# Where layer 0 of a four-layer expert FFN gets its deviations, when the weights are split, and who adds the residual

**Profiler page.** The page is one execution under the profiler, slowest core; times in us unless marked ns, Lnnn a source line. Parts: engine busy times, 40 slices in busy tenths (PEclk is TensorE's granted clock), DMA queues, the critical chain, the costliest instruction groups (busy, mean ns, idle before and its releaser), DMA issues. The chain is left out here.

```text
span 1378.5 us, 41462 instructions
## 1 busy us (share of the span) xinstructions
PE 1270.3 (92%) x15611; PEld 966.0 (70%) x15611; DVE 1203.2 (87%) x3492; ACT 1128.8 (82%) x1931; POOL 714.0 (52%) x559
## 2 busy tenths in 40 slices
PE   5898999999997689997889979999999999999998
PEld 3576778777776578954567657777777777776776
DVE  4799989999998678977899979998999999999986
ACT  3598999999996656766899968888888888888886
POOL 7276777777776864542334333344333344444343
PEclk9999999999998679999999999999999999999999
DMA  5985676676663279820000000000000000000000
GB/s 157 240 217 156 191 184 183 188 189 183 191 183 86 49 198 209 216 53 1 2 2 2 2 1 2 2 2 2 2 2 2 2 2 2 2 10 17 10 17 17
DMA packets 196269, 109.41 MB, mean 79 GB/s; under 512 B 89740, under 2 KB 194028, under 8 KB 196076
## 3 DMA queue, kind: packets, MB, share of 16 engines
q1 hardware_dynamic: 122032, 84.65, 22.1%
q10 hardware_dynamic: 74044, 22.17, 7.3%
HBM read 67.62 MB, written 39.03 MB: 77 GB/s over the span
## 5 line engine op out<-in xcount | busy, mean ns | idle before, releaser
L1649 POOL TENSOR_TENSOR gl<-gf,gh 128x1024 f16<-128x1024 f32 x128 | 290.6, 2270 | 461.7 <-ACT gh L1671 461.7
L1666 ACT ACTIVATE gf<-pair,b1c 128x512 f32<-128x512 f32 x512 | 329.5, 680 | 77.1 <-PE pair L1846 76.9
L1863 PE MATMUL pair<-w2p,gh 128*128 128x128 f16 x4096 | 356.9, 219 | 4.3 <-DVE hs L1745 2.6
L1863 PE MATMUL pair<-w2p,gl 128*128 128x128 f16 x2048 | 349.7, 219 | 0.0
L1846 PE MATMUL pair<-xh,w1p 128*128 128x512 f16 x1024 | 328.3, 382 | 7.3 <-DVE w1p L1046 7.3
L405 POOL TENSOR_TENSOR pl<-p,ph 128x1024 f16<-128x1024 f32 x128 | 273.1, 2134 | 116.0 <-ACT ph L462 115.9
L1863 PEld LDWEIGHTS pair<-w2p,gh 128*128 128x128 f16 x4096 | 317.5, 98 | 20.8 <-DVE hs L1745 3.1
L1671 ACT ACTIVATE gh<-gf 128x1024 f16<-128x1024 f32 x256 | 270.6, 1057 | 23.6 <-ACT gf L1666 0.4
L1731 DVE SCALAR_TENSOR_TENSOR gl<-gf,gh 128x1024 f16<-128x1024 f32 x128 | 164.0, 1281 | 42.0 <-ACT gh L1671 41.5
L1863 PEld LDWEIGHTS pair<-w2p,gl 128*128 128x128 f16 x2048 | 200.3, 98 | 0.0
L1846 PE MATMUL pair<-xl,w1p 128*128 128x512 f16 x512 | 195.7, 382 | 0.0
(11 more groups left out here) (252 smaller groups left out, 2458.0 us busy)
## 6 DMA issues: line engine op xcount, KB each, us to landing
KS<-k_parts_dram SPq DMA_DIRECT2D x64, 384.0 KB, 4.5
k_parts_dram<-kh SPq DMA_DIRECT2D x64, 256.0 KB, 3.3
cx<-in_ctx_dram ACTq DMA_DIRECT2D x30, 512.0 KB, 4.7
k_parts_dram<-kl SPq DMA_DIRECT2D x64, 128.0 KB, 3.6
w1p<-in_L_ffn_w_dram SPq DMA_DIRECT2D x8, 512.0 KB, 6.0
w2p<-in_L_ffn_w_dram SPq DMA_DIRECT2D x8, 512.0 KB, 8.0
QS<-q_parts_dram ACTq DMA_DIRECT2D x128, 24.0 KB
K<-k_parts_dram SPq DMA_DIRECT2D x8, 384.0 KB
```

Of the source, the lines that this page charges most:

```text
L1649: pool.tensor_tensor(gl[u.m2][:, 0:h, :], gf[u.m2][:, 0:h, :], gh[u.m2][:, 0:h, :], ALU.subtract).then_inc(d_loP, 1)
L1666: act.activation(gf[u.m2][:, c, :], hb[c][:, :], ACT.Gelu, scale=1.0 / WS, bias=b1c[:, u.step.expert(u.e), c]).then_inc(d_g, 1)
L1863: last = pe.matmul(yb[v.m2][:, t * D:(t + 1) * D], g[:, c, t * P:(t + 1) * P], w2p[:, le, part, c, :].rearrange("p a h -> p (a h)"), start ...
```

**Starting point.**

| | before |
|---|---|
| median of three runs | 1382.77 us |
| lowest and highest | 1380.51 and 1383.1 us |
| the profiled execution, its own time | 1380.24 us |
| its span in the trace | 1378.5 us |
| mean granted TensorE clock | 0.97 |
| busy: TensorE, VectorE, ScalarE, GpSimd | 1270.3 (92%), 1203.2 (87%), 1128.8 (82%), 714.0 (52%) us |

**Reference program.**

```python
x = x + xattn(layernorm(x), ctx)
x = x + attn(layernorm(x))
h = layernorm(x)
for l in range(4):
    logits = h @ rw[l] + rb[l]
    vals, idx = top_k(softmax(logits), 2); vals = vals / vals.sum()
    xhat = (h - mean(h)) * rsqrt(var(h) + 1e-5)
    g = gelu((xhat * ln_g[l, e] + ln_b[l, e]) @ w1[l, e] + b1[l, e])     # each expert e
    y = g @ w2[l, e] + b2[l, e]
    h = sum over the chosen e of val_e * (h + y)
x = x + h
```

**Modification.** For layer 0 the inverse deviation of `hs` is no longer measured on `hs`: with the variance v and inverse deviation r of the attention's sum, the variance of its layer norm is v·r·r, and `expert_scale` makes the second inverse deviation from that for many tiles at once. `normalise_first` makes layer 0's normalised tokens from `xs` directly. The first block's normalising, transposing and halving move into the attention's drain. The late tiles' deviations (24 to 31) move from the end of the drain into steps 1 and 2. One expert's weights are split in each of steps 1 to 12, and TensorE waits for each expert's split by itself, in the first block of each layer. `hs` of blocks 4 to 7 is written by VectorE in steps 2 to 5. In the last layer GpSimd adds the residual `xs` to `hs`.

```diff
+        SCALED = HEAD + 2 * RSTD_STEPS + 4
+        LATE_R = SCALED + NT - HEAD + RSTD_STEPS
+        LATE_SCALED = LATE_R + RSTD_STEPS + 3
+        def expert_scale(dve, own, base):
+            dve.wait_ge(e_ln, base)
+            dve.scalar_tensor_tensor(vE[:, own], mv3[:, own, 1], 1.0, rs3[:, own], ALU.mult, ALU.mult).then_inc(e_ln, 1)
+            dve.wait_ge(e_ln, base + 1)
+            dve.scalar_tensor_tensor(vE[:, own], vE[:, own], 1.0, rs3[:, own], ALU.mult, ALU.mult).then_inc(e_ln, 1)
+            dve.wait_ge(e_ln, base + 2)
+            inverse_deviation(dve, seed, rsE[:, own], rwE[:, own], rt3[:, own], vE[:, own], e_ln, base + 2)
+            dve.scalar_tensor_tensor(rrE[:, own], rs3[:, own], 1.0, rsE[:, own], ALU.mult, ALU.mult).then_inc(e_ln, 1)
+        def normalise_first(dve, n):
+            dve.wait_ge(e_ln, SCALED if 4 * n + 4 <= HEAD else LATE_SCALED)
+            wait(dve, d_xT, n)
+            for k in range(4):
+                t = 4 * n + k
+                dve.tensor_scalar(xc[:, k, :], xs[:, t, :], mv3[:, t, 0:1], rrE[:, t:t + 1],
+                                  ALU.subtract, ALU.mult).then_inc(d_x, 1)
+        def tokens_high(act, n):
+            act.wait_ge(d_xT, n + 1)
+            act.activation(xh[n % 2][:, :], bank[6][:, :], ACT.Copy).then_inc(d_xh, 1)
+        def tokens_low(dve, n):
+            dve.wait_ge(d_xh, n + 1)
+            dve.tensor_tensor(xl[n % 2][:, :], bank[6][:, :], xh[n % 2][:, :], ALU.subtract).then_inc(d_xl, 1)
 
...
-                                for t in range(8):
+                                for t in range(4):
...
                                 act.activation(warm[:, :], gain[:, 0:1], ACT.Gelu)
+                                for t in range(4, 8):
+                                    attended(act, t)
+                            if at == (NBLK, 1):
+                                tokens_high(act, 0)
                                 high_weights(act, 2)
-                            if at == (NBLK, 1):
-                                for t in range(8, 12):
-                                    attended(act, t)
...
+                            if at == (7, 3):
+                                expert_scale(dve, slice(0, HEAD), HEAD + RSTD_STEPS + 1)
                             if at == (NBLK, 0):
-                                dve.wait_ge(d_hs, 8)
-                                for k in range(8):
-                                    dve.bn_stats(st8[:, k, :], hs[:, k, :]).then_inc(d_ln, 1)
-                                dve.wait_ge(d_ln, 8)
-                                for k in range(8):
-                                    dve.bn_aggr(mv8[:, k // 4, k % 4, :], st8[:, k, :]).then_inc(d_ln, 1)
-                            if at == (NBLK, 1):
-                                flat = lambda r: r[:, :, :].rearrange("p i k -> p (i k)")
-                                dve.wait_ge(d_ln, 16)
-                                inverse_deviation(dve, seed, flat(rs8), flat(rw8), flat(rt8),
-                                                  mv8[:, :, :, 1].rearrange("p i k -> p (i k)"), d_ln, 16)
-                                for k in range(4):
-                                    dve.tensor_scalar(xc[:, k, :], hs[:, k, :], mv8[:, 0, k, 0:1], rs8[:, 0, k:k + 1],
-                                                      ALU.subtract, ALU.mult).then_inc(d_x, 1)
-                            if at in ((7, 3), (NBLK, 1)):
-                                le = (7, NBLK).index(at[0])
-                                dve.wait_ge(e_b1, le + 1)
-                                low_weights(dve, le)
-                    def attended_late():
-                        b = slice(HEAD, NT)
-                        done = HEAD + RSTD_STEPS + 1
-                        for t in range(HEAD, NT):
-                            dve.bn_aggr(mv3[:, t, :], st2[:, t, :]).then_inc(e_ln, 1)
-                        dve.wait_ge(e_ln, done + NT - HEAD)
-                        inverse_deviation(dve, seed, rs3[:, b], rw3[:, b], rt3[:, b], mv3[:, b, 1], e_ln, done + NT - HEAD)
-                        dve.scalar_tensor_tensor(nb3[:, b], mv3[:, b, 0], -1.0, rs3[:, b], ALU.mult, ALU.mult).then_inc(e_ln, 1)
+                                normalise_first(dve, 0)
+                                for le in range(2):
+                                    dve.wait_ge(e_b1, le + 1)
+                                    low_weights(dve, le)
+                            if at == (NBLK, 2):
+                                tokens_low(dve, 0)
                     blocks(step, prepare)(dve)
-                    dve.wait_ge(c_st, 2 * NT)
-                    attended_late()
...
+                            if at == (NBLK, 1):
+                                pe.wait_ge(d_x, 4)
+                                pe.wait_ge(c_oc, NT)
+                                for k in range(4):
+                                    last = pe.transpose(bank[6][:, k * P:(k + 1) * P], xc[:, k, :], ident[:, :])
+                                last.then_inc(d_xT, 1)
...
-                        if splits and split and e in split_units:
-                            split(eng, 2 * cur.n + (E - 2 + split_units.index(e)))
+                        if split and cur and 1 <= cur.n <= LE - E and e == split_unit:
+                            split(eng, E - 1 + cur.n)
...
-                for s in range(1, 1 + SPLITS):
-                    run(0, s, False, splits=True)
-                if ready:
-                    ready()
-                for s in range(1 + SPLITS, NSTEP - 2):
+                for s in range(1, NSTEP - 2):
...
+                        if u and f and final and e == 0:
+                            blk = slice(4 * f.block, 4 * f.block + 4)
+                            pool.wait_ge(d_x, 4 * f.n + 4)
+                            pool.tensor_tensor(hs[:, blk, :], hs[:, blk, :], xs[:, blk, :], ALU.add).then_inc(d_sum, 1)
...
+                        if not u and f and e == 1:
                             high_weights(act, 3)
-                            for t in range(12, 16):
-                                attended(act, t)
...
-                    LATER = {(1, 1): (16, 20), (1, 3): (20, 24), (2, 1): (24, 28), (2, 3): (28, NT)}
+                    LATER = {(0, 3): (8, 12), (1, 3): (12, 16)}
...
+                    def late_deviations():
+                        own = slice(HEAD, NT)
+                        for t in range(HEAD, NT):
+                            dve.bn_aggr(mv3[:, t, :], st2[:, t, :]).then_inc(e_ln, 1)
+                        dve.wait_ge(e_ln, SCALED + NT - HEAD)
+                        inverse_deviation(dve, seed, rs3[:, own], rw3[:, own], rt3[:, own], mv3[:, own, 1], e_ln, SCALED + NT - HEAD)
+                    def attended_late(n):
+                        dve.wait_ge(e_ln, LATE_R if 4 * n + 4 > HEAD else HEAD + RSTD_STEPS + 1)
+                        for t in range(4 * n, 4 * n + 4):
+                            dve.tensor_scalar(hs[:, t, :], xs[:, t, :], mv3[:, t, 0:1], rs3[:, t:t + 1],
+                                              ALU.subtract, ALU.mult).then_inc(d_hs, 1)
...
-                        if final and v.e == 0:
-                            due = v.step.n - LAST + 2
-                            dve.wait_ge(d_sum, min(due, NBLK) if isinstance(due, int) else due)
+                        if v.step.layer == 0 and v.e == 0:
+                            dve.wait_ge(d_hs, 4 * v.step.n + 4)
+                        if v.step.layer == L - 1 and v.e == 0:
+                            dve.wait_ge(d_sum, v.step.block + 1)
...
-                        own = lambda t: t[:, :, :].unsqueeze(3).broadcast_to((P, 4, E, E))
-                        dve.tensor_tensor(sd4[:, :], rw4[f.m2][:, :], rs4[f.m2][:, :], ALU.mult).then_inc(d_r, 1)
...
+                        mine = lambda t: t[:, :, :].unsqueeze(3).broadcast_to((P, 4, E, E))
+                        if f.layer == 0:
+                            own = slice(4 * f.n, 4 * f.n + 4)
+                            dve.tensor_tensor(sd4[:, :], rwE[:, own], rsE[:, own], ALU.mult).then_inc(d_r, 2)
+                            dve.tensor_copy(lc[:, :, :], per_layer(rbR)).then_inc(d_r, 1)
...
-                        opening = at is not None and at[0] == 0
                         if u and f and e == 0:
-                            normalise(f, final)
-                        if u and third and e == 1 and not opening:
+                            if f.layer == 0:
+                                normalise_first(dve, f.n)
+                            else:
+                                normalise(f)
+                        if third and e == 1 and third.layer:
                             deviations(third)
-                        if f and e == 1:
-                            dve.wait_ge(d_xh, f.n + 1)
-                            dve.tensor_tensor(xl[f.m2][:, :], tbk[:, :], xh[f.m2][:, :], ALU.subtract).then_inc(d_xl, 1)
```

(90 more changed lines are left out.)

**Forecast.** The prediction took TensorE to bound the FFN, its long waits all being for VectorE. It summed 9.8 + 5 + 6 + 2 - 2 = 20.8 us, so 1382.8 - 20.8 = 1362 us, range 1354 to 1371.

**After the run.** The edit cost 0.62% of the run time.

The change makes the kernel slower: 1389.21 us (median of eight runs) against 1380.71 us for the kernel before, run beside it, a ratio of 1.0062 with a 95% interval of 1.0043 to 1.0081. The profiled execution's span is 1386.4 us, against 1378.5 us.

What follows compares the result with a forecast made beforehand.

Steps and rivals of the forecast that it cites:

- The wait for the last weight split: TensorE's 7.3 us wait in the FFN for the last weight split is removed outright: 9.8 us gained, clock dip included.
- The seam between attention and FFN: TensorE's 5.9 us wait for xl there shrinks, with the first block halved in the drain and late deviations gone: 5 us.
- Steps 0 to 6: VectorE loses layer 0's deviations and half the splits there, shortening waits for xc, hs and some xl: 6 us gained.
- Steps 7 to 12: Each gets one split on a VectorE 92% busy; about 9 us of work, mostly absorbed by slack: 2 us charged.
- The last layer: GpSimd takes eight adds, 5.5 us of VectorE, most of it hidden: 2 us gained.
- The way to a slower time: VectorE falls behind in steps 7 to 12, each losing 4 us, 24 us in all: about 1386 us; chance of slower 0.04.

**Why the prediction was wrong.**

A step is one block of 512 tokens through the four experts' units; its length is taken from its first GELU instruction to that of the next step. The change gained 14.4 us (4.7 between attention and FFN, 5.5 in steps 0 and 1, 4.2 in step 6) and lost 21.5 us (14.4 in steps 2 to 5, 7.1 in steps 7 to 13).

The main cause: the change puts new VectorE work at the one place in a step where nothing fits, between the last unit and the normalising of the next block (`xc`). In steps 4 to 6 four instructions that write `hs`, the input of layer 0, stand there, together with the split of one expert's weights into halves. GpSimd's running instruction holds the first of the four for 1.3 to 1.6 us; delayed by that and by the split, the normalising runs into GpSimd's next instruction, its fourth instruction takes 2.30 us instead of 0.34, and TensorE waits 3.4 to 3.7 us and then runs at a granted clock of 0.94 over the step. These three steps take 82.3 us. With the `hs` instructions moved to after unit 1 they take 69.4 us, with them on ScalarE 70.0, with the split alone moved to after unit 2 they take 68.4, and with GpSimd's instruction halved in columns and VectorE's program untouched 68.2. The last one shows that GpSimd's hold makes the stall, not the amount of VectorE's work.

Point by point:

- **The wait for the last weight split, taken as 9.8 us with its clock.** Right in mechanism and size: that wait is gone. Before, step 6 took 31.57 us where its neighbours took 23.50, and step 7, behind the wait, ran at a granted clock of 0.94 and took 23.64 us where the next took 22.25: 8.1 + 1.4 = 9.5 us were to be had. Steps 7 and 8 of the kernel before:

```profile
809.07:832.71 23.64, 23.64 (x259) 16.68 (x258) 15.97 (x51) 19.33 (x27) 8.57 (x4) 0.94 0.01 2
832.71:854.96 22.25, 22.25 (x259) 16.26 (x258) 20.39 (x67) 19.26 (x27) 8.81 (x4) 1.00 0.01 1
```

  Step 6 took 27.33 us in the change, as the new stall took 3.8 us back.
- **The seam between attention and FFN, 5 us.** Right: from the attention's last exponential to the first GELU it takes 20.42 us instead of 25.12, 4.7 us less.
- **Steps 0 to 6, a gain of 6 us because VectorE loses the deviations and half the splits.** This is the step that failed. Steps 0 and 1 gained 5.5 us, but steps 2 to 5 lost 14.4 us. The prediction subtracted what leaves VectorE and did not place what arrives: the four `hs` instructions that the program puts at the end of steps 2 to 5 (they run in steps 3 to 6 by this measure), and the chains of small instructions for the late tiles in steps 1 and 2. The chains cost step 2 by themselves: with them put back at the end of the attention's drain, step 2 falls from 27.02 to 22.74 us. In the change TensorE's wait in step 2 is 3.9 us for the low half `gl` behind the chain, one link of which GpSimd held:

```profile
676.35 2.12 POOL L1653 TENSOR_TENSOR gl<-gf,gh 128x1024 f16<-128x1024 f32 x1 [4.11 <-ACT gh L1680]
676.36 2.13 DVE L49 SCALAR_TENSOR_TENSOR rs<-rs 128x8 f32<-128x8 f32 x1
...
678.93 1.23 DVE L1742 SCALAR_TENSOR_TENSOR gl<-gf,gh 128x1024 f16<-128x1024 f32 x1
```

- **Steps 7 to 12, a charge of 2 us for six splits.** Mis-sized: a split after unit 3 lengthens the step behind it from 22.27 to 23.49 us, so the six cost 7.3 us. (Step 7 bears the split of step 6, another 1.2 us, and has its clock back, 1.4 us: that makes the 7.1 us of steps 7 to 13.) Steps 4 and 5 before, with one split after unit 2 and one after unit 3, took 23.50 us, no more than a step with the latter alone: it is the one after unit 3 that costs. One split a step means twelve such places instead of six. With the split moved to after unit 2, number and amount unchanged, steps 7 to 12 took 22.72 us each and step 13 22.26 us.
- **The last layer, a gain of 2 us from GpSimd's add.** Missed: its regular steps take 23.05 us, before 22.97 (the 0.6 us that steps 23 to 30 are shorter in all comes from one step of the trace before, which took 24.55 us). Nor does the add look hidden before: those steps took 0.7 us more than the 22.27 us of the layer ahead. The add takes 2.19 us on GpSimd and its next `gl` instruction starts as it ends; a small VectorE instruction that took 0.16 us before takes 0.97 us under it. That this swap makes up the 0.69 us saved was read from the trace and not tried alone:

```profile
1204.81 2.19 POOL L1659 TENSOR_TENSOR hs<-hs,xs 128x512 f32<-128x512 f32 x1 [1.77 <-DVE xc L1720]
1206.95 2.14 POOL L1653 TENSOR_TENSOR gl<-gf,gh 128x1024 f16<-128x1024 f32 x1
...
1208.13 0.97 DVE L38 SCALAR_TENSOR_TENSOR rw<-mv 128x4 f32<-128x4 f32 x1
```

- **The way to a slower time, VectorE falling behind by 4 us in each of steps 7 to 12.** Its total of 1386 us is near the measured 1389, but by another road, and so by luck: those steps lost 1.2 us or less each, and losses of 2.5 to 4.1 us a step came in steps 2 to 5, where VectorE was hardly busier than before or less so (in step 3, 22.36 us against 22.04, held time included; in step 5, 21.23 against 22.12).

The gains were real and were covered up: with the `hs` instructions after unit 1, the split after unit 2 and the late chains at the end of the drain, the kernel took 1364.68 us, 0.9883 of the kernel before [0.9846, 0.9919], although the seam then is as long as before the change, 25.31 us.

**What to carry to other kernels.**

Moving work off a busy engine is not the whole sum: ask for each instruction that arrives what stands right behind it in that engine's queue, and who waits for that. Where GpSimd runs beside VectorE, look for a mean duration that departs from that of the same form elsewhere (619 ns against 341 here): here it was a hold, and it counted as busy time, so neither VectorE's busy share nor its waits show it. A hold costs only where something waits behind it: moved to after unit 1, the same instructions were held too, and steps 4 and 5 took no longer than before the change (23.12 and 22.84 us against 23.50). A cost that depends on the place in a repeated step was better bunched than spread here: a step with two splits took 23.50 us, one with a single split at the costly place 23.49.

**What the runs showed of the hardware.**

A small VectorE instruction of the forms TENSOR_SCALAR and SCALAR_TENSOR_TENSOR that works in SBUF alone and met GpSimd's running low-half subtraction ended with it: 1.62 us instead of 0.33 (`hs`), 2.30 instead of 0.34 (`xc`), 2.13 instead of 0.17 (a 128x8 link of the chain). Not every instruction was held. The bias add at 758.40 us, which has one input in PSUM, took its usual 0.69 us beside the same GpSimd instruction, and in the FFN of the kernel before the 112 BATCH_NORM_STATS2 instructions that ran inside a GpSimd instruction took 0.27 to 0.29 us, as the others did, though they work in SBUF alone. The Trainium skill, page SBUF — State Buffer, section "SBUF: two separate sides", says that the two engines share a port pair as an exclusive lock for a whole instruction, taken by VectorE in a two-port mode or with two inputs in SBUF. The traces agree, with the numbers above and with the run in which the halved GpSimd instruction removed the stall.

The order of two starts this close cannot be read from the trace. The fourth `xc` instruction is recorded as starting at 764.07 us, 0.07 us ahead of GpSimd's at 764.14 us, and it was still the one that waited; a 128x16 `sel` instruction of the kernel before is recorded at 639.87 us, 0.02 us behind GpSimd's at 639.85 us, and took its usual 0.17 us.

TensorE's clock followed the waits. Before, steps 4 and 5 ran at a granted clock of 1.00; in the change, with a wait of 3.4 us or more in each, the stretches of these steps show 0.94, so the lower level of 1.2 GHz for part of them, and 23.94 us for matmuls that took 22.48 us. In the kernel before, the dip stands behind the 7.3 us wait at the end of step 6: step 7 held no wait, its stretch shows 0.94, and its 259 matmuls took 23.64 us where those of step 8 took 22.25 us at 1.00.
